# A recommender tower on one core: layers behind the fills, and the last gather's rows fetched one by one by SyncE

## The chip, the core and the metric

The kernel runs on one core of a Trainium2 chip. The time is the device time of one execution in microseconds, as the median of several runs. Five engines share the core: TensorE (PE) multiplies matrices, VectorE (DVE), ScalarE (ACT) and GpSimd (POOL) work on elements, and SyncE (SP) issues transfers. Each works through a list of its own and waits for the others at semaphores.

## What is computed

For each of 512 samples the reference looks up 32 rows of 256 numbers, one in each of 32 tables (1000, 1250 or 12500 rows), takes the dot products of all pairs of rows, adds 16 dense features, and puts this through three dense layers:

```python
e = stack([tbl_f[ids[:, f]] for f in range(32)], axis=1)        # [512, 32, 256]
z = einsum('bnd,bmd->bnm', e, e)[:, iu, ju]                     # 496 pairs, i < j
h = concatenate([z, dense_ctx], axis=1)                         # [512, 512]
h = maximum(h @ W_top1 + b_top1, 0)                             # [512, 512]
h = maximum(h @ W_top2 + b_top2, 0)                             # [512, 256]
y = h @ W_top3                                                  # [512, 1]
```

All of it is float32.

## The kernel before

The samples are worked on in 16 batches of 32, and the dense layers in 4 blocks of 128 samples, that is 4 batches.

**Look-ups.** Six of the small tables are looked up by TensorE: one-hot matrices (VectorE makes them from the row numbers) are multiplied with the tables, which SyncE loads in pieces of 256 KB and ScalarE and VectorE split into a high and a low part (lines 391 to 404, 475 to 493, 585 to 605). That fills the first 73 us. The result is kept in SBUF (`kept`) and copied into each batch's operand `xt` later.

**Gathers.** The other 26 tables' rows come by 104 indirect gathers that GpSimd issues (line 379), each 128 rows of 1 KB into one of 14 places of `rows`. A gather holds 4 fields of 32 samples. Thirteen of them serve two batches.

**Fills.** TensorE transposes one or two gathers into one of three PSUM banks (a "fill", `fill`, lines 607 to 621), and ScalarE or VectorE copies the bank into `xt` (`take_xt`). There are 57 fills. The first 20 stand between the look-ups; the table `FILLS_IN` (line 68) gives the number of the others in each of 15 rounds. Before it refills a place of `rows`, GpSimd waits for the transposes of what was there and, for fills of the rounds, for the first half of the dot products of the round after (lines 369 to 375).

**Rounds.** Round r begins with the dot products of batch r (`dots`, two halves, line 648). ScalarE and VectorE move the products out of PSUM into `pairs` (`move`), and SyncE copies a few rows of `pairs` to other partitions ("sides", `place_sides`, line 341), for a whole block at once, and for the last block by batch. Layer 1 of a block needs all of its pairs and its sides (`pairs_complete`, line 659). The tables `LAYER1_IN`, `LAYER2_IN` and `LAYER3_IN` (lines 71 to 75) say in which round which part of a layer stands. On TensorE a round is: products, layer 2, layer 3, layer 1, then the fills. In the last round (14), flips 0 and 1 and turn 0 stand ahead of the last two fills.

**The last block.** Its layer 1 goes by batch and with the operands exchanged (`flip`, line 683: 24 matmuls that put samples on the partitions), and is then turned back by a transpose (`turn`, line 693) from a copy that ScalarE or VectorE makes (`copy_flipped`); `relu_turned` makes `h1` of it. After the last batch's products come flip 2, layer 2 of block 2, turn 1, flip 3, layer 3 of block 2, turns 2 and 3, and layers 2 and 3 of the last block.

**SyncE's list.** First tables and row numbers. The loads of tables 2 to 5 wait each until TensorE has used the piece that was there (`chunk_used`, line 316). Then come six parts of `w1`, each behind a wait for a fill (line 334), then `w2`, then the sides and dense features of each block (lines 344 to 356), and the output. Every engine's list is worked through in order, so what stands behind a wait waits too.

Each matmul of float32 operands of layers 1 to 3, of the products and of the flips shows as two records in the trace; a transpose is one.

Of the kernel before, what the change touches and what calls it, by code (L numbers as in the profile page):

```python
# [13 lines left out]
P = 128  # L14
# [56 lines left out]
LAYER1_IN = {5: (0, [0, 1, 2]), 6: (0, [3, 4, 5]), 7: (0, [6, 7]), 9: (1, [0, 1, 2]), 10: (1, [3, 4, 5]),  # L71
             11: (1, [6, 7]), 13: (2, [0, 1, 2, 3]), 14: (2, [4, 5, 6, 7])}
RELU1_IN = {7: 0, 11: 1, 14: 2}
LAYER2_IN = {8: 0, 12: 1}
LAYER3_IN = {9: 0, 13: 1}
# [5 lines left out]
def build_tower(nc, table, first_ids, ids, small_tables, small_ids, dense, w1, w2, b2, w3, out):  # L81
# [14 lines left out]
    with ExitStack() as ctx:  # L96
# [25 lines left out]
        rows = sb("rows", [P, ROWS, D])  # L122

# [47 lines left out]
        gathered = [sem(f"gathered{n}") for n in range(ROWS)]  # L171
        transposed = sem("transposed")
# [126 lines left out]
        def _(sp):  # L299
# [5 lines left out]

            for k in range(LOOKED_UP):
# [6 lines left out]
                for c in range(0, CHUNKS, 2):  # L313
# [4 lines left out]
                    if k == 0 and c == 0:  # L318
# [25 lines left out]
            for b in range(NB):  # L344
# [17 lines left out]
        def _(pool):  # L362
# [5 lines left out]
            for f in range(NF):  # L368
# [15 lines left out]
        def _(dve):  # L384
# [62 lines left out]
            for r in range(ROUNDS):  # L447
                if r:
                    move(r - 1)
                for n in KEPT_IN.get(r, ()):  # L450
                    take_kept(n)
                for f in fills_in(r):
                    if f == NF - 2:

                        move(NM - 2)
                        copy_flipped(1)
                    take_xt(f)
            move(NM - 1)
            copy_flipped(2)
            dve.wait_ge(biases_in, 32)  # L460
            dve.wait_ge(l2_done, (NB - 1) * N2)
            for k in range(N2):
                nc.vector.tensor_scalar(h2[:, k, :], l2_ps[k], b2_sb[:, k:k + 1], 0.0,
                                        ALU.add, ALU.max).then_inc(h2_ready, 1)
# [7 lines left out]
        def _(act):  # L472
# [83 lines left out]
            for r in range(ROUNDS):  # L556
# [4 lines left out]
                if r in LAYER2_IN:  # L561
                    relu2(LAYER2_IN[r], l2_ps, range(N2))
                if r in LAYER3_IN:
                    keep_y(LAYER3_IN[r], l3_ps)
# [286 lines left out]
```

## Time and profile before

| | us |
|---|---|
| runs | 208.24, 209.06, 209.98; median 209.06 |
| the profiled execution's own time | 208.16 |
| its span, first to last instruction | 206.3 |
| busy: TensorE | 164.3 (80%) |
| busy: GpSimd | 102.9 (50%) |
| busy: VectorE | 88.9 (43%) |
| busy: ScalarE | 72.2 (35%) |

Busy time is what the profile counts as an engine's own instructions. The issue of a transfer by SyncE is not counted as busy, but its timeline shows it. The chain of waits that ended last is on TensorE for 56% of the span. The arrow in a row names what ended an engine's idle time; "issue" means that nothing the profile shows ended it, "remote" a release whose source the profile does not know.

### The profile page before, as it was taken

What the parts mean: (1) busy time and instruction counts of PE and PEld (TensorE: products, weight loads), DVE (VectorE), ACT (ScalarE), POOL (GpSimd) and SP (SyncE); (2) the same over time, 40 slices, a digit from 0 to 9 for tenths busy, and PEclk for the clock granted to TensorE, in tenths of its full rate; (3) what the DMA queues carried; (4) which work ended last, traced back from release to release, by engine and by line L of the source; (5) the groups of instructions that cost most, each with busy time, mean ns of one, the idle gap of its engine ahead of it and who ended that gap; (6) DMA issues with size and microseconds to landing.
All of it is one profiled execution on the core that took longest, in us unless ns stands there. A gap on an engine that the chain in (4) does not pass through costs nothing.

```text
span 206.3 us, 4579 instructions
## 1 busy us (share of the span) xinstructions
PE 164.3 (80%) x1862; PEld 142.7 (69%) x1862; DVE 88.9 (43%) x287; ACT 72.2 (35%) x178; POOL 102.9 (50%) x110
## 2 busy tenths in 40 slices
PE   7999976999499658948989289578956689389895
PEld 7888844888288557837878189468944589279774
DVE  3999033860193035566509207060655014063440
ACT  3457353912295053332330404140233031034331
POOL 1877774787387560555465732735527434600000
PEclk9999995799889955996999859958999679969999
DMA  5999563865266451132232320313113221300000
GB/s 160 266 372 371 181 191 104 305 206 161 76 230 206 151 214 45 54 100 68 74 84 73 102 68 24 111 54 111 52 54 93 70 76 39 105 15 3 6 5 0
DMA packets 11518, 24.15 MB, mean 117 GB/s; under 512 B 3061, under 2 KB 3537, under 8 KB 11498
## 3 DMA queue, kind: packets, MB, share of 16 engines
q0 software_dynamic: 4992, 13.64, 21.7%
q1 hardware_dynamic: 6362, 9.97, 14.9%
q8 instruction: 15, 0.25, 0.5%
q10 hardware_dynamic: 144, 0.26, 0.4%
q14 instruction: 5, 0.04, 0.1%
HBM read 23.74 MB, written 0.00 MB: 115 GB/s over the span
## 4 chain that ended last, share of the span: by engine, by line
PE 56%; another core or an unknown queue 19%; issue 11%; ACT 8%; DVE 5%; POOL 0%; POOLq 0%; ACTq 0%
PE bank L648 21%; PE bank L600 12%; PE xt_ps L620 6%; PE bank L654 6%; PE bank L710 4%; ACT xt L498 3%; PE bank L683 3%; PE xt_ps L738 2%; ACT kept L493 2%; ACT high L486 1%; DVE low L403 1%; DVE one_hot L398 1%; PE bank L718 1%; PE xt_ps L710 1%
## 5 line engine op out<-in xcount | busy, mean ns | idle before, releaser
L379 POOL DMA_INDIRECT rows<-table,row_ids x104 | 102.2, 983 | 75.8 <-PE bank L648 31.2
L648 PE MATMUL bank<-xt 128*64 128x64 f32 x1024 | 47.5, 251 | 27.8 <-issue 17.5
L648 PEld LDWEIGHTS bank<-xt 128*64 128x64 f32 x1024 | 42.2, 163 | 34.1 <-issue 22.6
L498 ACT COPY xt<-xt_ps 128x512 f32<-128x512 f32 (+1 forms) x44 | 22.9, 560 | 65.9 <-remote 37.8
L409 DVE COPY xt<-xt_ps 128x512 f32<-128x512 f32 (+1 forms) x13 | 8.2, 630 | 63.0 <-PE xt_ps L620 40.2
L620 PE MATMUL xt_ps<-ident,rows 128*128 128x128 f32 x208 | 29.5, 287 | 5.3 <-issue 5.2
L600 PE MATMUL bank<-one_hot,high 128*128 128x512 f32 x96 | 29.4, 426 | 3.2 <-issue 3.1
L398 DVE TENSOR_SCALAR one_hot<-small_ids_sb,first_sb 128x512 fp32r<-128x512 int32 x48 | 21.4, 486 | 23.3 <-remote 15.2
L620 PEld LDWEIGHTS xt_ps<-ident,rows 128*128 128x128 f32 x208 | 25.4, 149 | 7.0 <-issue 5.6
L600 PE MATMUL bank<-one_hot,low 128*128 128x512 f32 x96 | 27.7, 408 | 1.4 <-issue 1.4
L430 DVE COPY pairs<-bank 32x48 f32<-32x48 f32 x138 | 27.9, 202 | 2.2
L600 PEld LDWEIGHTS bank<-one_hot,high 128*128 128x128 f32 x96 | 18.6, 201 | 9.0 <-issue 5.7
L600 PEld LDWEIGHTS bank<-one_hot,low 128*128 128x128 f32 x96 | 19.5, 203 | 5.7 <-issue 1.2
L654 PE MATMUL bank<-pairs,w_sb 128*128 128x128 f32 x144 | 20.1, 299 | 0.0
L654 PEld LDWEIGHTS bank<-pairs,w_sb 128*128 128x128 f32 x144 | 18.6, 210 | 1.1 <-issue 0.7
L403 DVE TENSOR_TENSOR low<-small_sb,high 128x512 fp32r<-128x512 f32 x24 | 16.4, 685 | 0.6 <-issue 0.3
L493 ACT COPY kept<-bank 128x512 f32<-128x512 f32 x11 | 11.5, 1151 | 13.6 <-remote 11.6
L486 ACT CAST high<-small_sb 128x512 fp32r<-128x512 f32 x23 | 13.7, 632 | 5.5 <-DMA small_sb<-small_tables 4.5
L426 DVE COPY pairs<-bank 14x104 f32<-14x104 f32 x46 | 11.7, 254 | 7.6 <-PE bank L648 7.2
L519 ACT COPY pairs<-bank 32x48 f32<-32x48 f32 x54 | 10.3, 192 | 0.8
L710 PE MATMUL bank<-h,w_sb 128*128 128x128 f32 x48 | 7.9, 331 | 0.0
L710 PEld LDWEIGHTS bank<-h,w_sb 128*128 128x128 f32 x48 | 7.2, 238 | 0.4 <-issue 0.2
(39 smaller groups left out, 53.2 us busy)
## 6 DMA issues: line engine op xcount, KB each, us to landing
small_sb<-small_tables SPq DMA_DIRECT2D x23, 256.0 KB
rows<-table,row_ids POOLq DMA_INDIRECT x104
w_sb<-w SPq DMA_DIRECT2D x6, 256.0 KB
small_ids_sb<-small_ids SPq DMA_DIRECT2D x5, 256.0 KB
w_sb<-w SPq DMA_DIRECT2D x1, 512.0 KB
small_ids_sb<-small_ids ACTq DMA_DIRECT2D x1, 256.0 KB
small_sb<-small_tables SPq DMA_DIRECT2D x2, 128.0 KB, 3.6
ids_sb<-ids SPq DMA_DIRECT2D x1, 100.0 KB
```

What stands on the lines that cost most here:

```text
L379: nc.gpsimd.indirect_dma_start(rows[:, i % ROWS, :], None, table, bass.IndirectOffsetOnAxis(ap=row_ids[:, i:i + 1], axis=0)).then_inc(gath ...
L398: nc.vector.tensor_scalar(one_hot[:, i % ONE_HOTS, :], small_ids_sb[:, k % TABLE_IDS, :], chunk_rows_sb[:, c:c + 1], None, ALU.is_equal).t ...
L403: nc.vector.tensor_tensor(low[:, k, c - 1:c + 1, :], small_sb[:, k, c - 1:c + 1, :], high[:, k, c - 1:c + 1, :], ALU.subtract).then_inc(lo ...
L430: done = nc.vector.tensor_copy(to, source)
L486: nc.scalar.copy(high[:, k, c:c + 2, :], small_sb[:, k, c:c + 2, :]).then_inc(high_ready, 1)
L493: nc.scalar.copy(kept[:, c, :, k], banks[FOUND_BANKS[k][c]][:]).then_inc(found_kept, 1)
L498: nc.scalar.copy(*fill_parts(f)).then_inc(xt_act, 1)
L600: last = nc.tensor.matmul(banks[FOUND_BANKS[k][d]][:], part[:, k % TABLES, c, d * P:(d + 1) * P], one_hot[:, i % ONE_HOTS, :], start=(c == ...
L620: last = nc.tensor.transpose(to, rows[:, i % ROWS, c * P:(c + 1) * P], ident[:])
L648: done = nc.tensor.matmul(dots_ps[n % 2][quads, g, :], x, x, start=(c == 0), stop=(c == DC - 1))
L654: done = nc.tensor.matmul(to, w1_sb[:, j, n * P:(n + 1) * P], own_pairs[:, b % 2, j, :], start=(j == 0), stop=(j == JJ - 1))
L710: done = nc.tensor.matmul(to[n], w2_sb[:, k, n * P:(n + 1) * P], h1[:, b % 2, k, :], start=(k == 0), stop=(k == N1 - 1))
```

## The change

On TensorE a round becomes: products, fills, layer 2, layer 3, layer 1. The tables are called `LAYER1_BEHIND`, `LAYER2_BEHIND` and `LAYER3_BEHIND`, and all their entries are a round earlier, but for layer 3 of block 2, which is new in the table, and the split of block 2's layer 1 (five and three halves instead of four and four). ScalarE's relus and copies of y keep their rounds.

In round 14 flip 0, layer 2 of block 2 and turn 0 stand ahead of all four fills, and flip 1 goes behind the last batch's products. Flip 3 is cut in two around turn 2. Layer 2 of the last block is computed for the first 96 samples around turn 3, and for the last 32 behind it.

The last gather (number 103) is no longer GpSimd's. SyncE loads each of its 128 row numbers from `row_ids` into a register and issues a transfer of that row of 1 KB into a buffer of its own, `last_rows`. The rows are spread over SyncE's list: two behind each of the 16 pieces of tables 2 to 5, five behind each of six parts of `w1`, 20 behind `w2`, and 46 behind the sides of block 0.

```diff
-LAYER1_IN = {5: (0, [0, 1, 2]), 6: (0, [3, 4, 5]), 7: (0, [6, 7]), 9: (1, [0, 1, 2]), 10: (1, [3, 4, 5]),
-             11: (1, [6, 7]), 13: (2, [0, 1, 2, 3]), 14: (2, [4, 5, 6, 7])}
+LAYER1_BEHIND = {4: (0, [0, 1, 2]), 5: (0, [3, 4, 5]), 6: (0, [6, 7]), 8: (1, [0, 1, 2]), 9: (1, [3, 4, 5]),
+                 10: (1, [6, 7]), 12: (2, [0, 1, 2, 3, 4]), 13: (2, [5, 6, 7])}
...
-LAYER2_IN = {8: 0, 12: 1}
-LAYER3_IN = {9: 0, 13: 1}
+LAYER2_BEHIND = {7: 0, 11: 1}
+RELU2_IN = {8: 0, 12: 1}
+LAYER3_BEHIND = {8: 0, 12: 1, 14: 2}
+Y_IN = {9: 0, 13: 1}
+
+ROWS_BY_SP = {"tables": 2, "weights": 5, "behind weights": 20, "behind block 0": 46}
...
+            fetched = iter(range(P))
+
+            def fetch_rows(count):
+
+                for p in itertools.islice(fetched, count):
+                    row = sp.value_load(row_ids[p:p + 1, NG - 1:NG], min_val=0, max_val=table.shape[0] - 1)
+                    sp.dma_start(last_rows[p:p + 1, :], table[bass.ds(row, 1), :]).then_inc(last_gathered, 16)
...
+                    if k >= TABLES:
+                        if k == TABLES and c == 0:
+                            sp.wait_ge(ids_ready, 2)
+                        fetch_rows(ROWS_BY_SP["tables"])
...
                 sp.dma_start(w1_sb[:, j, :], w1[:, j, :]).then_inc(w1_in, 16)
+                fetch_rows(ROWS_BY_SP["weights"])
             sp.dma_start(w2_sb[:], w2).then_inc(w2_in, 16)
+            fetch_rows(ROWS_BY_SP["behind weights"])
...
                     place_sides(b, slice(0, BLOCK), sides_in[b])
+                    if b == 0:
+                        fetch_rows(ROWS_BY_SP["behind block 0"])
...
-            for f in range(NF):
+            for f in range(NF - 1):
...
-                    pe.wait_ge(gathered[i % ROWS], 16 * (i // ROWS + 1))
+                    if i < NG - 1:
+                        pe.wait_ge(gathered[i % ROWS], 16 * (i // ROWS + 1))
+                    else:
+                        pe.wait_ge(last_gathered, 16 * P)
...
+            def last_layer2(n, samples):
+                for k in range(N1):
+                    done = nc.tensor.matmul(last_l2_ps[n][:, samples], w2_sb[:, k, n * P:(n + 1) * P],
+                                            h1[:, (NB - 1) % 2, k, samples], start=(k == 0), stop=(k == N1 - 1))
+                return done
...
             for r in range(ROUNDS):
                 dots(2 * r)
                 dots(2 * r + 1)
-                if r in LAYER2_IN:
-                    layer2_of(LAYER2_IN[r])
-                if r in LAYER3_IN:
-                    layer3(LAYER3_IN[r], l3_ps)
-                if r in LAYER1_IN:
-                    b, halves = LAYER1_IN[r]
+                if r == ROUNDS - 1:
+                    flip(0)
+                    layer2_of(NB - 2)
+                    turn(0)
+                for f in fills_in(r):
+                    fill(f)
+                if r in LAYER2_BEHIND:
+                    layer2_of(LAYER2_BEHIND[r])
+                if r in LAYER3_BEHIND:
+                    layer3(LAYER3_BEHIND[r], l3_ps)
+                if r in LAYER1_BEHIND:
+                    b, halves = LAYER1_BEHIND[r]
                     for i in halves:
                         layer1_half(b, i)
-                for f in fills_in(r):
-                    if f == NF - 2:
-
-                        flip(0)
-                        flip(1)
-                        turn(0)
-                    fill(f)
             for half in (2 * NM - 2, 2 * NM - 1):
                 dots(half)
+            flip(1)
             flip(2)
-            layer2_of(NB - 2)
             turn(1)
-            flip(3)
-            layer3(NB - 2, l3_ps)
+            flip_ready(3)
+            flip_chunks(3, range(JJ // 2))
             turn(2)
+            flip_chunks(3, range(JJ // 2, JJ))
+            early = slice(0, (BATCHES - 1) * SAMPLES)
+            late = slice((BATCHES - 1) * SAMPLES, BLOCK)
+
+            pe.wait_ge(last_h1_act, len(TURNED_BY_ACT) - 1)
+            pe.wait_ge(last_h1_dve, BATCHES - len(TURNED_BY_ACT))
+            last_layer2(0, early)
             turn(3)
-
+            last_layer2(1, early)
             pe.wait_ge(last_h1_act, len(TURNED_BY_ACT))
-            pe.wait_ge(last_h1_dve, BATCHES - len(TURNED_BY_ACT))
             for n in range(N2):
-                for k in range(N1):
-                    layer2(NB - 1, n, k, last_l2_ps)
+                last_layer2(n, late).then_inc(l2_done, 1)
             layer3(NB - 1, last_l3_ps)
```

Three places show how it moves instructions. The first is TensorE's list of the kernel before from round 13's products to the last batch's (line 648 is the products, 718 layer 3, 654 layer 1, 620 the fills' transposes, 683 the flips, 693 a turn):

```order
L648 MATMUL bank<-xt 64x64 x32
L718 MATMUL bank<-h,w_sb 1x128 x2
L654 MATMUL bank<-pairs,w_sb 128x128 x12
L620 MATMUL xt_ps<-ident,rows 128x128 x12
L620 MATMUL xt_ps<-ident,rows 128x2x64 x2
L648 MATMUL bank<-xt 64x64 x32
L654 MATMUL bank<-pairs,w_sb 128x128 x12
L620 MATMUL xt_ps<-ident,rows 128x128 x8
L683 MATMUL bank<-w_sb,pairs 32x128 x48
L693 MATMUL bank<-ident,flipped 128x128
L620 MATMUL xt_ps<-ident,rows 128x128 x4
```

Two lots of 12 layer-1 matmuls stand there, each ahead of fills, and the second is in round 14.

The same stretch of TensorE's list in the change (674 is the products, 646 the fills, 680 layer 1, 716 the flips, 744 layer 2, 727 a turn, 758 layer 3):

```order
L674 MATMUL bank<-xt 64x64 x32
L646 MATMUL xt_ps<-ident,rows 128x128 x12
L646 MATMUL xt_ps<-ident,rows 128x2x64 x2
L680 MATMUL bank<-pairs,w_sb 128x128 x9
L674 MATMUL bank<-xt 64x64 x32
L716 MATMUL bank<-w_sb,pairs 32x128 x24
L744 MATMUL bank<-h,w_sb 128x128 x8
L727 MATMUL bank<-ident,flipped 128x128
L646 MATMUL xt_ps<-ident,rows 128x128 x10
L646 MATMUL xt_ps<-ident,last_rows 128x128 x2
L758 MATMUL bank<-h,w_sb 1x128 x2
```

Nine layer-1 matmuls are left in round 13, behind the fills, and none in round 14, where one flip and layer 2 stand between the products and the fills.

The third is SyncE's list in the change, from one piece of a table (line 338) to the next (319 and 320 are the two lines of `fetch_rows`; the plain ISA rows are register instructions); in the kernel before, the two loads of pieces follow each other:

```order
L338 DMA small_sb<-small_tables 128x512
L319 TENSOR_LOAD row_ids
L319 ISA x2
L320 ISA
L320 DMA last_rows<-table 1x256
```

Between two pieces this sequence for a row stands twice; behind `w2` it stands 20 times and behind the sides of block 0 46 times.

## Rows read from the trace of the kernel before

**Rows 1.** The page's first line and TensorE's busy time.

```profile
span 206.3 us, 4579 instructions
...
PE 164.3 (80%) x1862; PEld 142.7 (69%) x1862; DVE 88.9 (43%) x287; ACT 72.2 (35%) x178; POOL 102.9 (50%) x110
```

**Rows 2.** Waits: engine and line, released by; us in total, times, longest us.

```profile
POOL rows L379 <- PE bank L648: 31.2, 10, 5.3
...
PE bank L648 <- ACT xt L498: 5.8, 5, 2.7
```

**Rows 3.** Timeline of GpSimd, one run of gathers: start us, us, instruction, idle before.

```profile
109.47 0.95 POOL L379 DMA_INDIRECT rows<-table,row_ids  x1 [2.04 <-PE bank L648]
...
117.05 0.95 POOL L379 DMA_INDIRECT rows<-table,row_ids  x1 [0.30 <-issue]
```

**Rows 4.** Timeline of TensorE beside that run.

```profile
113.80 0.32 PE L648 MATMUL bank<-xt 128*64 128x64 f32 x3 [0.46 <-issue]
115.22 0.35 PE L648 MATMUL bank<-xt 128*64 128x64 f32 x3 [1.10 <-issue]
...
119.55 1.77 PE L648 MATMUL bank<-xt 128*64 128x64 f32 x28 [0.45 <-issue]
```

**Rows 5.** Timeline of GpSimd, the last run of gathers (98 to 103).

```profile
172.24 0.94 POOL L379 DMA_INDIRECT rows<-table,row_ids  x1 [5.10 <-PE bank L648]
173.48 0.95 POOL L379 DMA_INDIRECT rows<-table,row_ids  x1 [0.30 <-issue]
...
178.48 0.95 POOL L379 DMA_INDIRECT rows<-table,row_ids  x1 [0.30 <-issue]
```

**Rows 6.** Timeline of TensorE from round 13's layer 1 to the end.

```profile
172.85 2.94 PE L654 MATMUL bank<-pairs,w_sb 128*128 128x128 f32 x24
175.63 1.47 PE L620 MATMUL xt_ps<-ident,rows 128*128 128x128 f32 x12
180.82 0.44 PE L620 MATMUL xt_ps<-ident,rows 128*128 128x128 f32 x2 [3.72 <-issue]
181.83 3.54 PE L648 MATMUL bank<-xt 128*64 128x64 f32 x64 [0.57 <-ACT xt L498]
185.30 2.94 PE L654 MATMUL bank<-pairs,w_sb 128*128 128x128 f32 x24
...
193.13 2.08 PE L648 MATMUL bank<-xt 128*64 128x64 f32 x64 [0.57 <-ACT xt L498]
195.15 1.52 PE L683 MATMUL bank<-w_sb,pairs 128*32 128x128 f32 x48
196.60 2.05 PE L710 MATMUL bank<-h,w_sb 128*128 128x128 f32 x16
...
203.85 0.60 PE L718 MATMUL xt_ps<-h,w_sb 128*1 128x128 f32 x4 [0.44 <-DVE h L468]
```

**Rows 7.** Timeline of ScalarE, the copies of round 13's fills.

```profile
180.18 1.59 ACT L498 COPY xt<-xt_ps 128x512 f32<-128x512 f32 x3 [6.97 <-remote]
```

**Rows 8.** Timeline of SyncE (its issues), from the weights on.

```profile
56.60 16.46 SPq L335 DMA_DIRECT2D w_sb<-w  x6
73.10 0.43 SPq L336 DMA_DIRECT2D w_sb<-w  x1
96.23 1.43 SPq L341 DMA_DIRECT2D pairs<-pairs  x2
...
126.26 1.29 SPq L341 DMA_DIRECT2D pairs<-pairs  x2
...
204.77 0.25 SPq L358 DMA_DIRECT2D out<-y  x1
```

**Rows 9.** VectorE's smallest instruction: line, form, duration ns min/median/max, start.

```profile
L388 DVE CUSTOM_DVE_ANT_0 row_ids<-first_sb x1: 161/161/161, 4.7 to 4.7; 128x8 uint16<-128x8 uint16 x1
```

**Rows 10.** Timeline of TensorE, layer 1 of block 0 and the products of batch 8.

```profile
102.55 2.27 PE L654 MATMUL bank<-pairs,w_sb 128*128 128x128 f32 x18
...
125.22 2.08 PE L648 MATMUL bank<-xt 128*64 128x64 f32 x64
```

More of the change, by code:

```diff
@@ L1 @@
+import itertools
 from contextlib import ExitStack
@@ L122, in build_tower @@
         rows = sb("rows", [P, ROWS, D])
+        last_rows = sb("last_rows", [P, D])
         xt = sb("xt", [P, KEEP, DC, SAMPLES, N_FIELDS])
@@ L171, in build_tower @@
         gathered = [sem(f"gathered{n}") for n in range(ROWS)]
+        last_gathered = sem("last_gathered")
         transposed = sem("transposed")
@@ L451, in _ @@
                     take_kept(n)
+                if r == ROUNDS - 1:
+                    move(NM - 2)
+                    dve.wait_ge(biases_in, 32)
+                    dve.wait_ge(l2_done, (NB - 1) * N2)
+                    for k in range(N2):
+                        nc.vector.tensor_scalar(h2[:, k, :], l2_ps[k], b2_sb[:, k:k + 1], 0.0,
+                                                ALU.add, ALU.max).then_inc(h2_ready, 1)
                 for f in fills_in(r):
-                    if f == NF - 2:
-                        move(NM - 2)
-                        copy_flipped(1)
                     take_xt(f)
             move(NM - 1)
+            copy_flipped(1)
             copy_flipped(2)
[L460 to L464, printed above, removed]
             dve.wait_ge(turned, 3)
@@ L560, in _ @@
                     take_kept(n)
-                if r in LAYER2_IN:
-                    relu2(LAYER2_IN[r], l2_ps, range(N2))
-                if r in LAYER3_IN:
-                    keep_y(LAYER3_IN[r], l3_ps)
+                if r in RELU2_IN:
+                    relu2(RELU2_IN[r], l2_ps, range(N2))
+                if r in Y_IN:
+                    keep_y(Y_IN[r], l3_ps)
                 if r in RELU1_IN:
@@ L567, in _ @@
                     relu1(b, banks[4 if b % 2 == 0 else 0][:].rearrange("p (k m) -> p k m", k=N1))
+                if r == ROUNDS - 1:
+                    copy_flipped(0)
+                    move(NM - 2)
+                    relu_turned(0)
                 for f in fills_in(r):
-                    if f == NF - 2:
-                        move(NM - 2)
-                        copy_flipped(0)
-                        relu_turned(0)
                     take_xt(f)
+            keep_y(NB - 2, l3_ps)
             move(NM - 1)
@@ L577, in _ @@
             copy_flipped(3)
-            keep_y(NB - 2, l3_ps)
             relu_turned(3)
@@ L615, in fill @@
                 for t, i in enumerate(fill_gathers(f)):
-                    pe.wait_ge(gathered[i % ROWS], 16 * (i // ROWS + 1))
+                    if i < NG - 1:
+                        pe.wait_ge(gathered[i % ROWS], 16 * (i // ROWS + 1))
+                    else:
+                        pe.wait_ge(last_gathered, 16 * P)
+                    of = rows[:, i % ROWS] if i < NG - 1 else last_rows
                     for c in range(DC):
@@ L619, in fill @@
                         to = shared_places(f)[:, c] if shared(f) else xt_ps[f % 3][:, at:at + P]
-                        last = nc.tensor.transpose(to, rows[:, i % ROWS, c * P:(c + 1) * P], ident[:])
+                        last = nc.tensor.transpose(to, of[:, c * P:(c + 1) * P], ident[:])
                 last.then_inc(transposed, 1)
@@ L663, in pairs_complete, with flip_ready @@
                 pe.wait_ge(sides_in[b], 16 * len(SIDE_PLACES))
-            def flip(m):
+            def flip_ready(m):
                 b = NB - 1
@@ L680, in flip, with flip_chunks @@
                     pe.wait_ge(last_h1_act, 1)
-                for j in range(JJ):
+            def flip(m):
+                flip_ready(m)
+                flip_chunks(m, range(JJ))
+            def flip_chunks(m, chunks):
+                b = NB - 1
+                for j in chunks:
                     for q in range(QUADS):
@@ L685, in flip @@
                                                 w1_sb[:, j, q * P:(q + 1) * P], start=(j == 0), stop=(j == JJ - 1))
-                done.then_inc(flip_done, 1)
+                if chunks[-1] == JJ - 1:
+                    done.then_inc(flip_done, 1)
             def turn(m):
```

4 lines of the change are left out of this document (1 added, 3 removed).

## The prediction

> **What bounds the kernel now.** I read the page first [rows 1]: TensorE is busy for 164.3 us of a span of 206.3, so four fifths of the time are its own work and some 40 us are stops. The waits come next [rows 2]. GpSimd waits 31.2 us for TensorE's dot products (it may issue a gather only when the first half of a later batch's products is done), and TensorE waits 5.8 us for ScalarE's copies out of PSUM, in 5 places. Neither engine is full, and each waits for the other in turn, so the rounds have to be read one by one.
>
> The timelines of one round show how they hang together. After batch 6's products GpSimd issues seven gathers in a row, from 109.47 to 118.00 us [rows 3]. TensorE is in the middle of batch 7's products, and in the same stretch its rows thin out to three matmuls after a gap of about 1.1 us; at 119.55, 1.55 us after the last gather is issued, it runs 28 at full pace [rows 4]. The last batches repeat it: GpSimd issues gathers 98 to 103, six of them, from 172.24 to 179.43 [rows 5]. TensorE's record has the four fills of batch 14 at 175.63 and 180.82 [rows 6], but the copies that need them start at 180.18 after 6.97 us of idleness [rows 7], 0.75 us after the last gather is issued; then come the products of batch 14 at 181.83. What makes TensorE slow beside a run of gathers no row tells. What the rows give is a rule of thumb: a round's next products come about 0.75 to 1.7 us after the last gather of the run, or after TensorE's own work where that is longer. From 185 us on there are no gathers, and TensorE's work alone sets the end.
>
> SyncE has room. After the second weight load at 73.10 it issues nothing until block 0's sides at 96.23, and then nothing until block 1's at 126.26 [rows 8].
>
> **The change, part by part.** All times are of the profiled execution, 208.16 us, 0.9 below the median of 209.06.
>
> *One gather fewer on GpSimd.* The last run has five gathers instead of six. A gather takes 1.25 us from start to start [rows 5]; the run ends at 178.18. Other runs keep their lengths.
>
> *Fills ahead of layers.* In round 13 the fills now follow the products at once and 9 of layer 1's matmuls stand behind them. The copies are made while TensorE still has layer 1, and the products of batch 14 wait only for the run's end: 178.18 + 0.75 = 178.93 instead of 181.83, **2.9 us** less. Work that covers the fills' copy: 9 matmuls, 18 records at 0.12 us (24 take 2.94 in [rows 6]), 2.2 us against a copy of 0.6.
>
> *Round 14.* Before, from the end of batch 14's products (185.37) to the last batch's (193.13): 7.76 us [rows 6]. In the change 12 layer-1 matmuls have moved a round ahead and flip 1 behind the last products, while layer 2 of block 2 moved in. Now flip 0 takes 1.5 (one flip is the 48 records at 195.15), layer 2 2.0, the turn 0.1, six gathers' transposes 1.5 (as at 175.63), the last copy 0.6 under layer 3: 5.7. **2.1 us** less.
>
> *The tail.* Before, from 195.2 to layer 3 at 203.85: 8.65 us. Now flips 1 and 2 at 3.0, flip 3 at 1.5, three turns 0.3, the early 96 samples of layer 2 at three quarters of 2.05, 1.55, the late 32 at one quarter to one half, 0.5 to 1.0, a relu 0.4: 7.3 to 7.8, and no wait for flip 3's sides, which now has 3.1 us. **1.0 us** less.
>
> *Rounds 10 to 12.* The three other waits for ScalarE's copies are 5.8 less the two of 0.57 before the last two batches [rows 2, 6], 4.7 us. Where GpSimd's run ends later than TensorE's work, hiding the copy gives nothing. I take **1.5** of it; the bounds are 0 and 4.7.
>
> *Block 0's layer 1 a round sooner.* Nine matmuls, 18 records of 2.27 us in [rows 10], move from round 5 into round 4, where the run of gathers is short and TensorE's own work sets the pace: plus 2.2, of which some 0.7 comes back in round 7, where layer 2 replaces layer 1. **1.5 us** more; bounds 0 and 2.2.
>
> Sum: -2.9 - 2.1 - 1.0 - 1.5 + 1.5 = **-6.0**, or 202.2 in the profile and 203.1 as the median. With the bounds (for the first term at least the 1.25 of the gather; for the second 1 to 3, the third 0.5 to 1.5) the gain is between 0.5 and 12 us.
>
> *The 128 rows on SyncE.* Each row is a register load, three register instructions and a DMA of one partition. A DMA issue on SyncE takes 0.25 us for the one-partition store and 0.72 for the sides' [rows 8]. No row shows a register load of a word in SBUF. From below it is nothing; from above it is the 1.5 us between the store's issue and the end of the span [rows 1, 8], in which a whole transfer is made and waited for. The nearest is VectorE's smallest instruction, which reads and writes 8 columns of SBUF in 0.16 us [rows 9]. With four steps of 0.04 (the gap between issues in rows 8) a row costs r = 0.16 + 0.25 + 0.16 = **0.57 us**; bounds 0.3 and 2.2. Until block 0's sides SyncE has, from 56.6, the last piece's issue, its two rows, 50 rows more and seven weight loads of 0.47 with their gaps: 56.6 + 0.4 + 3.3 + 52r against 96.2 us. That holds up to r = 0.69. Block 1's sides can go out at max(96.2, 60.3 + 52r) + 1.9 + 46r (1.9 for block 0's sides); with 3 us to land they have to be there when round 8's layer 1 begins, about 1.5 + 1.7 after the products that end at 127.3 [rows 10], 130.5. That holds up to r = 0.67. So at 0.57 the fetches cost nothing: what hides them is SyncE's idle time, and every DMA that waits behind them (small tables from 10 us on, six parts of w1, w2, the sides of blocks 0 and 1) keeps its time. In the table phase two rows take 1.1 us of the 1.8 between chunks. Without that cover TensorE stands still at layer 1, in order, with the products behind it and GpSimd's gathers behind those: each 0.1 us of r over 0.67 costs 9.8 us.
>
> The Trainium skill ("DMA: Bandwidth & Descriptors", section on latency and other measured facts) gives a floor of about 600 ns for a tensor_load. By it, an estimate, r would be 0.6 + 0.25 + 0.16 = 1.0 and the kernel would take about 235 us; no row here shows it.
>
> **The rivals.**
>
> *SyncE is late.* The place is layer 1 of blocks 0 and 1, the point r = 0.67. At r = 0.8 block 1's sides land at 62.2 + 78.4 + 3 = 143.6, 13.1 late: 216 us. At 1.1 they land at 173.0, 42.5 late: 245. For it: the bounds of r reach to 2.2, and the margin over 0.57 is small. Against it: every short row of the sequencers is under 0.3. Chance 0.25, of it 0.10 up to 219 us and 0.15 beyond. The floor that the Trainium skill states ("DMA: Bandwidth & Descriptors", latency and other measured facts) would lead here.
>
> *The gathers' runs set the pace.* If products after a run come late whatever stands before them, the first term is only 1.25, rounds 10 to 12 give nothing and the early layer costs its 2.2: 1.25 + 1.0 + 0.5 - 2.2 is 0.5 less, 207 to 211 us. For it: 31.2 us of mutual waits [rows 2]. Against: there are no gathers after 179 us, where half of the gain lies. Chance 0.16.
>
> *The row fetches disturb TensorE as the gathers seem to.* Then the thinned stretches between 10 and 126 us grow; two more of some 5 us would give 213 us. Against it: nothing in rows 3 and 4 ties SyncE's DMAs to them. Chance 0.04.
>
> **The numbers.** The forecast has 0.55: 203 us, its own range 199.5 to 207. A measurement can tell about 1% from no change, 2.1 us. Up to 219 us the range takes in the second rival, the third and the near part of the first; 0.15 lies beyond and some 0.03 below 199.5. Faster by over 1% (under 207.0): 0.55 and a little of the second rival, 0.56; within: 0.16; slower: 0.28.
>
> **What would show it.** In the changed kernel's profile: SyncE's register loads and row issues, 128 of each, at 0.57 us a row, done before 126 us; no wait of TensorE before layer 1 of blocks 0 and 1; products of batch 14 within 1 us of the last gather; 5.7 us from them to the last products; 7.5 us from there to layer 3. A row of 0.7 us or more, or sides of block 1 after 131 us, makes the forecast wrong; so do products of batch 14 that still start 2 us or more after the last gather.

## The result: the row fetches make SyncE late, and the kernel takes 283 us

The changed kernel takes 283.18 us (median of ten runs, 280.44 to 285.75), the kernel before, measured beside it, 208.94 (ten runs, 207.55 to 210.53). The ratio is 1.354, with a 95% interval of 1.348 to 1.359. The prediction had 203 us and a range up to 219. Some executions take over 1.5% more than the fastest of the same kernel; the ratios here and below leave them out, so they can differ a little from the quotient of the medians.

The page of the changed kernel, its profiled execution being 284.25 us. The first part is busy time by engine; the last two lines are the chain that ended last, by engine and by line. They answer to [rows 1]:

```profile
span 282.3 us, 5379 instructions
...
PE 167.8 (59%) x1878; PEld 145.0 (51%) x1878; DVE 90.1 (32%) x287; ACT 73.9 (26%) x178; POOL 102.6 (36%) x109
...
SPq 39%; PE 34%; issue 21%; DMA 2%; ACT 2%; DVE 0%; POOL 0%; POOLq 0%
SPq L319 23%; SPq L320 14%; PE bank L622 9%; PE bank L674 8%; PE xt_ps L646 6%; PE bank L680 5%; PE xt_ps L778 1%; PE bank L716 1%; PE bank L744 1%; PE xt_ps L751 1%; DMA pairs<-pairs 1%; DMA small_sb<-small_tables 1%; ACT kept L516 1%; SPq L363 1%; SPq L338 1%
```

TensorE's own work has hardly grown (164.3 to 167.8 us), so the 76 us more of span are stops. SyncE's queue (SPq), which does no arithmetic, has 39% of the chain, and nearly all of it lies on the two lines of `fetch_rows` (319 and 320). The waits (engine and line, released by; us in total, times, longest) answer to [rows 2]:

```profile
POOL rows L403 <- PE bank L674: 111.2, 12, 44.7
...
PE bank L680 <- DMA pairs<-pairs: 75.1, 2, 40.2
ACT high L509 <- DMA small_sb<-small_tables: 31.8, 16, 4.0
```

The second row is new: TensorE stands in front of layer 1 (line 680) for 75.1 us in two waits for the sides, against none before. The difference of the medians is 74.2 us. GpSimd's wait for the products grows by 80 us (31.2 to 111.2), but it is a consequence: its gathers wait for products that stand behind that layer 1. The two waits in TensorE's timeline:

```profile
144.30 3.75 PE L680 MATMUL bank<-pairs,w_sb 128*128 128x128 f32 x18 [40.22 <-DMA pairs<-pairs]
...
212.16 3.94 PE L680 MATMUL bank<-pairs,w_sb 128*128 128x128 f32 x18 [34.85 <-DMA pairs<-pairs]
```

They are the first layer-1 matmuls of block 0 and of block 1. SyncE's timeline (start, us, issue, how many) shows why their sides were late; it answers to [rows 8]:

```profile
73.77 0.37 SPq L355 DMA_DIRECT2D w_sb<-w  x1
...
117.17 24.11 SPq L320 DMA_DIRECT2D last_rows<-table  x20
141.39 1.47 SPq L363 DMA_DIRECT2D pairs<-pairs  x2
144.16 65.00 SPq L320 DMA_DIRECT2D last_rows<-table  x46
209.26 1.37 SPq L363 DMA_DIRECT2D pairs<-pairs  x2
```

Each span runs from the first issue to the end of the last, so 20 rows are 19 steps and one issue. The 20 take 24.11 us, 1.26 a step, while TensorE stands still and no gather runs. The 46 take 65.00, 1.44 a step, but they are of two kinds. The timeline of the end of that stretch, behind the last gather of the run (which ends at 182.6):

```profile
184.98 24.17 SPq L320 DMA_DIRECT2D last_rows<-table  x20
```

These 20 again take 1.26 us a step; the 26 before them, most of them beside gathers, take 1.57 (from 144.16 to 184.98). Block 0's sides go out at 141.39 instead of 96.23, block 1's at 209.26 instead of 126.26. The lines of `fetch_rows` by operation (count; duration in ns, least, median and most; first and last start) show what a row consists of:

```profile
L319 SPq TENSOR_LOAD <-row_ids x128: 2/492/782, 10.9 to 208.0; - x128
L319 SPq FUSED_REGOPS  x128: 3/152/706, 11.4 to 208.5; - x128
L319 SPq SEQ_ASSERT  x128: 3/18/705, 11.7 to 208.7; - x128
...
L320 SPq DMA_DIRECT2D last_rows<-table x128: 2/255/1090, 12.3 to 208.9; - x128
```

The issue is the 0.25 us of the prediction. The load of one number into a register has a median of 0.49 us where the prediction took 0.16, and its neighbour 0.15 where it took 0.04. The two instructions of line 320 that are left out here add 0.04 and 0.03; with the gaps a row is 1.26 us.

### The profile page after: what moved, and what is told of

Read it like the earlier page. It is cut to its first block, busy times and chain, and to the rows that moved or that the text cites. A ratio compares the mean times of both kernels' runs of the same rounds, so it can differ in the third digit from the quotient of the medians.

```text
span 282.3 us, 5379 instructions
## 1 busy us (share of the span) xinstructions
PE 167.8 (59%) x1878; PEld 145.0 (51%) x1878; DVE 90.1 (32%) x287; ACT 73.9 (26%) x178; POOL 102.6 (36%) x109
## 4 chain that ended last, share of the span: by engine, by line
SPq 39%; PE 34%; issue 21%; DMA 2%; ACT 2%; DVE 0%; POOL 0%; POOLq 0%
SPq L319 23%; SPq L320 14%; PE bank L622 9%; PE bank L674 8%; PE xt_ps L646 6%; PE bank L680 5%; PE xt_ps L778 1%; PE bank L716 1%; PE bank L744 1%; PE xt_ps L751 1%; DMA pairs<-pairs 1%; DMA small_sb<-small_tables 1%; ACT kept L516 1%; SPq L363 1%; SPq L338 1%
## 5 line engine op out<-in xcount | busy, mean ns | idle before, releaser
L403 POOL DMA_INDIRECT rows<-table,row_ids x103 | 101.9, 990 | 155.1 <-PE bank L674 111.2
L680 PE MATMUL bank<-pairs,w_sb 128*128 128x128 f32 x144 | 20.9, 308 | 75.1 <-DMA pairs<-pairs 75.1
L680 PEld LDWEIGHTS bank<-pairs,w_sb 128*128 128x128 f32 x144 | 20.1, 224 | 75.8 <-issue 75.8
L674 PE MATMUL bank<-xt 128*64 128x64 f32 x1024 | 44.1, 236 | 23.3 <-issue 21.8
L674 PEld LDWEIGHTS bank<-xt 128*64 128x64 f32 x1024 | 39.0, 148 | 28.5 <-issue 25.8
L646 PE MATMUL xt_ps<-ident,rows 128*128 128x128 f32 x206 | 32.9, 315 | 6.5 <-issue 3.3
L646 PEld LDWEIGHTS xt_ps<-ident,rows 128*128 128x128 f32 x206 | 27.2, 162 | 10.1 <-issue 4.9
L622 PE MATMUL bank<-one_hot,low 128*128 128x512 f32 x96 | 28.4, 419 | 0.1
L509 ACT CAST high<-small_sb 128x512 fp32r<-128x512 f32 x23 | 14.3, 620 | 39.6 <-DMA small_sb<-small_tables 31.8
L716 PE MATMUL bank<-w_sb,pairs 128*32 128x128 f32 x192 | 6.8, 296 | 0.2 <-DMA pairs<-pairs 0.2
L716 PEld LDWEIGHTS bank<-w_sb,pairs 128*32 128x32 f32 x192 | 5.7, 120 | 0.8 <-issue 0.4
```

Source lines behind the costliest of these rows:

```text
L403: nc.gpsimd.indirect_dma_start(rows[:, i % ROWS, :], None, table, bass.IndirectOffsetOnAxis(ap=row_ids[:, i:i + 1], axis=0)).then_inc(gath ...
L622: last = nc.tensor.matmul(banks[FOUND_BANKS[k][d]][:], part[:, k % TABLES, c, d * P:(d + 1) * P], one_hot[:, i % ONE_HOTS, :], start=(c == ...
L646: last = nc.tensor.transpose(to, of[:, c * P:(c + 1) * P], ident[:])
L674: done = nc.tensor.matmul(dots_ps[n % 2][quads, g, :], x, x, start=(c == 0), stop=(c == DC - 1))
L680: done = nc.tensor.matmul(to, w1_sb[:, j, n * P:(n + 1) * P], own_pairs[:, b % 2, j, :], start=(j == 0), stop=(j == JJ - 1))
L716: done = nc.tensor.matmul(flip_ps[m][Q * q:Q * (q + 1), :], own_pairs[:, b % 2, j, m * SAMPLES:(m + 1) * SAMPLES], w1_sb[:, j, q * P:(q + ...
```

## Experiments

Every ratio is to runs of the kernel before on the same chip, made beside the variant's. Different variants ran on different chips.

**The order alone.** The changed order of layers and fills; the last gather is GpSimd's again, and SyncE fetches no row.

```diff
-                        fetch_rows(ROWS_BY_SP["tables"])
+                        pass
...
-            for f in range(NF - 1):
+            for f in range(NF):
```

> The changed kernel with the last gather back on GpSimd and no rows on SyncE; all the rest of the change stays. Theory A (SyncE is late: a row costs about 1.4 us and the sides of blocks 0 and 1 stand behind the rows) expects all of the 74 us to be gone: by the prediction's terms without the gather's 1.25 to 2.9 us, 203 to 207 us. Theory B (the new order on TensorE costs time by itself) expects over 213 us.

Measured: 203.98 us against 204.21, ratio 1.002 (0.998 to 1.006). The reordering as a whole brings nothing and costs nothing; all of the loss is in the row fetches.

**The rows alone.** The kernel before with `fetch_rows` at the same four places.

```diff
+                fetch_rows(ROWS_BY_SP["weights"])
             sp.dma_start(w2_sb[:], w2).then_inc(w2_in, 16)
+            fetch_rows(ROWS_BY_SP["behind weights"])
```

> The kernel before, with only the 128 row fetches on SyncE in place of the last gather, at the same places of its list as in the change. Theory A expects block 1's sides at about 209 us again and, from layer 1 of block 1 (139 us in the kernel before) to the end, the old 67 us: 278 to 284 us. Theory B expects well under 270, since the old order on TensorE is kept.

Measured: 272.0 us, ratio 1.340 (1.331 to 1.350), nearly the whole loss in the old order, but below the 278 to 284 us that had been expected. SyncE's timeline, and below it the waits:

```profile
139.43 62.17 SPq L318 DMA_DIRECT2D last_rows<-table  x46
201.70 1.37 SPq L361 DMA_DIRECT2D pairs<-pairs  x2
```

```profile
PE bank L680 <- DMA pairs<-pairs: 64.3, 2, 37.2
```

The same two waits, 10.8 us shorter in all. This isn't because layer 1 stands a round later here: TensorE comes to layer 1 of block 1 at the same time as in the changed kernel (177.5 and 177.3 us). SyncE is earlier: it issues the first part of `w1` at 68.40 instead of 73.77, the 46 rows take 2.8 us less, and block 1's sides go out at 201.70 instead of 209.26. Why the rows among the tables took less is not shown, nor what the earlier layers cost by themselves once SyncE is late.

**The same 128 transfers without the register.** Each row's transfer is issued one by one at the same places, from a row number known when the kernel is built; the rows are therefore other rows.

```diff
-                    row = sp.value_load(row_ids[p:p + 1, NG - 1:NG], ...)
-                    sp.dma_start(last_rows[p:p + 1, :], table[bass.ds(row, 1), :])...
+                    sp.dma_start(last_rows[p:p + 1, :], table[937 * p:937 * p + 1, :])...
```

> The changed kernel with 128 one-row transfers at the same places, but of fixed rows: no register load, no register arithmetic, no bounds check (the rows fetched are not those that the samples ask for). Theory A, in the form that the register load and what follows it are the cost: a row costs 0.3 to 0.5 us, under the 0.67 from which SyncE is late, so 201 to 205 us. If the one-row issue is itself the larger part (0.9 us or more), 235 us or more. If 128 small transfers in flight disturb TensorE (the prediction's fourth case), 208 to 215 with short issues.

Measured: 202.69 us, ratio 0.993 (0.987 to 0.999). SyncE's timeline:

```profile
75.33 5.68 SPq L319 DMA_DIRECT2D last_rows<-table  x20
...
96.63 13.74 SPq L319 DMA_DIRECT2D last_rows<-table  x46
124.92 1.30 SPq L362 DMA_DIRECT2D pairs<-pairs  x2
```

0.28 and 0.30 us a row, and the sides are on time. Both 128 transfers of 1 KB and the place where they stand are harmless; the register load and what belongs to it carry the loss.

**One transfer of 128 KB.** Behind `w2` SyncE loads rows 0 to 127 of the table into `last_rows` at once (other data again), and nothing one by one.

```diff
+            sp.dma_start(last_rows[:], table[0:P, :]).then_inc(last_gathered, 16)
```

> The changed kernel with the 128 rows fetched by one plain transfer of 128 KB behind w2 (rows 0 to 127 of the table, not those asked for). It shows the change without any cost on SyncE. The prediction's sum for the rest holds if this is 202 to 204 us; against the run with the last gather on GpSimd it gives the worth of one gather fewer: 1.2 to 2.9 us. If runs of gathers set the pace whatever the order, 206 to 209.

Measured: 201.66 us, ratio 0.992 (0.987 to 0.997). This is what the change could have reached if the last gather had come by a cheap way: 0.8% less than before, some 1.6 us, and 1.0% or 2 us less than the order alone, which has one gather more on GpSimd and no such transfer.

**Half of the rows.** 64 rows one by one (1, 3, 9 and 21 at the four places), the other partitions filled by one transfer of other rows.

```diff
-ROWS_BY_SP = {"tables": 2, "weights": 5, "behind weights": 20, "behind block 0": 46}
+ROWS_BY_SP = {"tables": 1, "weights": 3, "behind weights": 9, "behind block 0": 21}
```

> The changed kernel with 64 rows fetched one by one instead of 128 (1 behind a table piece, 3 behind a part of w1, 9 behind w2, 21 behind block 0's sides); the other 64 partitions get rows 0 to 63 of the table in one transfer, so these hold other data. Theory A (SyncE's list is late, and only what exceeds its idle time costs): a row at 1.24 us, 1.41 beside gathers, so the six parts of w1 end near 90 us, block 0's sides go out near 101, block 1's at 103 + 21 x 1.41 = 133 and land near 136, 5 us behind their use at 130.5. The time is 204 to 212 us, ratio 0.99 to 1.03. Rival B (each row costs something everywhere, through the queues or TensorE, in proportion to the rows): half of the 74 us, ratio 1.15 to 1.2.

Measured: 209.63 us, ratio 1.019 (1.008 to 1.029), inside what the first theory gave and far from the second. The wait, though, isn't where the theory had put it. SyncE's timeline, and below it TensorE's first layer-1 matmuls of block 0 and of block 1:

```profile
88.92 11.86 SPq L320 DMA_DIRECT2D last_rows<-table  x9
100.89 1.44 SPq L364 DMA_DIRECT2D pairs<-pairs  x2
103.63 29.46 SPq L320 DMA_DIRECT2D last_rows<-table  x21
133.20 1.37 SPq L364 DMA_DIRECT2D pairs<-pairs  x2
```

```profile
103.78 3.87 PE L681 MATMUL bank<-pairs,w_sb 128*128 128x128 f32 x18 [4.11 <-DMA pairs<-pairs]
...
136.88 2.27 PE L681 MATMUL bank<-pairs,w_sb 128*128 128x128 f32 x18
```

Against the variant with one transfer (0.992) half of the rows cost 2.7%, some 5.5 us, and all of them 36%, some 75 us: what counts is only what is left over once SyncE's idle time is used up. TensorE waits once at layer 1, for block 0's sides, 4.11 us. They go out at 100.89 and are used 2.9 us later, as block 1's were in the changed kernel (209.26 to 212.16). Block 1's go out at 133.20, so by the same 2.9 us they are there at 136.1, and TensorE, itself later by the first wait, comes to them at 136.88 and doesn't wait. The expectation had block 1's sides 5 us late and no wait for block 0's. So the mechanism, in order and at layer 1, is the one that was expected, but that the time came out inside the range is in part luck.

**What the runs of gathers cost.** The order alone, with gathers 50 to 103 left out; TensorE transposes old rows instead.

```diff
+                    if i >= 50:
+                        continue
```

> The run with the last gather on GpSimd (order of the change, no rows on SyncE), with gathers 50 to 103 left out: the fills transpose what lies in the row buffers, so the output is not the reference's. GpSimd issues nothing after some 78 us. Theory C (a run of gathers slows TensorE and its end sets the next products) expects the thin stretches after 80 us to go, and with them some 25 to 35 us: 168 to 180 us. The rival, theory D (the thin stretches are TensorE's own, whatever GpSimd does), expects them to stay and 195 us or more.

Measured: 169.5 us, ratio 0.816 (0.806 to 0.825): 39 us less. From 80 us on the products, thinned in [rows 4], now always run through. TensorE's timeline of rounds 13 and 14 without gathers, and below it the same rounds in the order alone, with them:

```profile
146.72 2.09 PE L668 MATMUL bank<-xt 128*64 128x64 f32 x64
148.74 1.52 PE L710 MATMUL bank<-w_sb,pairs 128*32 128x128 f32 x48
150.18 2.05 PE L738 MATMUL bank<-h,w_sb 128*128 128x128 f32 x16
...
154.46 2.09 PE L668 MATMUL bank<-xt 128*64 128x64 f32 x64
```

```profile
174.16 0.80 PE L665 MATMUL bank<-xt 128*64 128x64 f32 x19
...
178.85 2.40 PE L665 MATMUL bank<-xt 128*64 128x64 f32 x39 [0.45 <-issue]
181.18 2.79 PE L707 MATMUL bank<-w_sb,pairs 128*32 128x128 f32 x48
183.90 2.51 PE L735 MATMUL bank<-h,w_sb 128*128 128x128 f32 x16
...
188.63 2.08 PE L665 MATMUL bank<-xt 128*64 128x64 f32 x64
```

The 64 products take 2.09 us without gathers and 7.1 beside them. (Flip 0 behind them takes 1.52 and 2.79; the gathers have ended by then, and this is the granted clock's, see below.) This run takes away both the waits for rows and a slowing of TensorE by the gathers themselves, if there is one; the next run separates them.

**More places for gathered rows.** The order alone with 30 places from gather 48 on, so that GpSimd may run far ahead and no longer waits for products.

```diff
-                    if e >= EARLY:
-                        pool.wait_ge(dots_half_done, round_of(e) + 2)
+                    h = before_in(i)
+                    if h is not None:
+                        pool.wait_ge(transposed, next(e for e in range(f) if h in fill_gathers(e)) + 1)
```

> The run with the last gather on GpSimd, with 30 row places from gather 48 on (16 of them in small_sb, which is free once the look-ups are done) and without GpSimd's waits for the first half of later products. GpSimd can then run its gathers 46 to 103 almost without a pause, some 73 to 145 us. Complete and as the reference asks. Theory C in its strict form (TensorE hardly works beside gathers) expects no gain: 200 to 206 us, the stop only moved. If the mutual waits cost the time and not the gathers' presence, TensorE is free from 145 us on and the time is 180 to 195.

Measured: 221.16 us, ratio 1.062 (1.052 to 1.072), slower though GpSimd no longer waits for products, and outside both expectations (200 to 206 and 180 to 195 us). GpSimd issues 22 gathers without a stop from 67.36 to 95.14, and beside them and just behind TensorE's timeline reads:

```profile
74.36 1.35 PE L686 MATMUL bank<-xt 128*64 128x64 f32 x39 [1.03 <-ACT kept L531]
...
86.21 0.48 PE L686 MATMUL bank<-xt 128*64 128x64 f32 x3 [2.42 <-issue]
...
96.07 0.27 PE L686 MATMUL bank<-xt 128*64 128x64 f32 x1 [2.54 <-issue]
```

These are the 64 products of one batch, which need no row that is still to come, and late in the run they advance by one to three matmuls after each gap of 2.4 us, more slowly the longer the run is. So while a run of gathers is issued TensorE issues slowly, whether it waits for rows or not. The 31.2 us of waits in [rows 2] are by this not simply waste: without them there were fewer pauses between gathers, and in the pauses TensorE works. What in the chip couples the two is not shown by any run here.

**The tail, and the last gather issued early.** Three variants: the last gather issued by GpSimd ahead of gather 50 into `last_rows` in the changed order; the order alone with the tail of the kernel before (flip 3 whole, turns 2 and 3, layer 2 in one piece); and both together. A fourth puts the early gather alone into the kernel before.

```diff
+                if f == 27:
+                    nc.gpsimd.indirect_dma_start(last_rows[:], None, table, ...).then_inc(last_gathered, 16)
...
-            last_layer2(0, early)
             turn(3)
-            last_layer2(1, early)
             for n in range(N2):
-                last_layer2(n, late).then_inc(l2_done, 1)
+                last_layer2(n, slice(0, BLOCK)).then_inc(l2_done, 1)
```

> The order of the change, with the last gather issued by GpSimd as one gather into last_rows, ahead of gather 50, in a place where GpSimd idles for 5 us; SyncE fetches no rows. Complete and as the reference asks. Theory C expects what the run with one plain transfer had, 0.8% below the kernel before (ratio 0.988 to 0.996), since the last run of gathers is one shorter and the early one is hidden. If one gather fewer in the last run is worth nothing, 1.00.

> The run with the last gather on GpSimd, and behind the last batch's products flip 3 in one piece, turns 2 and 3, and the last block's layer 2 in one piece for all 128 samples, as before the change. In the trace of that run the stretch from the last products to layer 3 took 9.4 us, in the kernel before 8.65: theory E (the cut into 96 and 32 samples costs more in extra weight loads than it hides) expects this run 0.5 to 1.0 us faster than it, ratio 0.995 to 1.0 against the kernel before; the rival, as the prediction had it, expects it 1.0 us slower, ratio 1.003 to 1.009.

> The changed order, the last gather issued by GpSimd long ahead (before gather 50) into last_rows, no row on SyncE, and the tail of the kernel before (flip 3 whole, then turns 2 and 3, then layer 2 of the last block whole). Theory C (the runs of gathers set the pace of the rounds, TensorE's own work that behind them) and E (the cut tail costs weight loads): the last run is 1.25 us shorter and the tail 1.0 us shorter than in the changed order alone: 0.98 of before, range 0.97 to 0.99. Rival: the early gather only lengthens another run and the tail is a matter of noise: 1.00.

> The kernel before in its own order, with only the last gather issued by GpSimd ahead of gather 50 into a buffer of its own. Theory C: the last run has five gathers, so batch 14's products come 1.25 us sooner, and the gather adds 1.25 us to a run in the table phase or in round 1, where it may or may not be covered: ratio 0.990 to 1.000. If the order of the layers is what carries a gain, this stays at 1.000 and the run beside it in the new order is lower by 1.5% or more.

| | us | ratio (95%) |
|---|---|---|
| changed order, early gather | 207.37 | 0.988 (0.976 to 1.000) |
| changed order, old tail | 206.03 | 0.983 (0.971 to 0.996) |
| changed order, early gather, old tail | 202.01 | 0.983 (0.974 to 0.991) |
| kernel before, early gather | 207.00 | 1.010 (1.004 to 1.015) |

Two of the four lie outside what was expected: the old tail gained more (0.983 for 0.995 to 1.0), and the early gather in the kernel before lost (1.010 for 0.990 to 1.000). The early gather is worth nothing: alone it makes the kernel before about 1% slower, and beside the old tail it leaves the ratio where it was. It only moves one gather from the last run into an earlier one. The old tail is better than the new one. Its end in the timelines, first with the new tail (the order alone), then with the old one:

```profile
196.86 2.76 PE L742 MATMUL xt_ps<-h,w_sb 128*128 128x96 f32 x24
200.07 0.60 PE L749 MATMUL xt_ps<-h,w_sb 128*1 128x128 f32 x4 [0.44 <-DVE h L485]
```

```profile
197.89 2.05 PE L742 MATMUL xt_ps<-h,w_sb 128*128 128x128 f32 x16 [0.37 <-ACT h L552]
200.38 0.60 PE L749 MATMUL xt_ps<-h,w_sb 128*1 128x128 f32 x4 [0.44 <-DVE h L485]
```

The old tail's 16 records at 128 samples take 2.05 us, 0.128 each; the new one's 24 take 2.76, 0.115 each, although eight of them have 96 samples and 16 only 32. From the last products' end the new tail takes 9.4 us (190.7 to 200.07) and the old one 8.3 (192.1 to 200.38). That 1.1 us is half a per cent; the two ratios, from different chips, lie 1.9% apart, and the rest of that difference stays open. Changed order with the old tail, with or without the early gather, is the only version here that beats the kernel before by more than its interval with the right rows, by some 1.7%; that it is 2% or more is not shown.

**The kernel before once more,** for its trace on the same chip as the last ones.

> The kernel before, unchanged but for a comment, for its trace on the same chip as the two above. Expected: ratio 1.00, products of batch 14 ending near 6 us after the last gather, 7.8 us to the last batch's products, 8.7 us from their end to layer 3.

Measured: 206.46 us against 205.63, one run. From the last gather's end to the end of batch 14's products it has 5.5 us, from there to the last products 7.8, and from their end to layer 3 8.6, as the trace before has 5.9, 7.8 and 8.7. So these stages can be compared between chips to within some 0.4 us.

## Why the prediction was wrong, step by step

**The row on SyncE: the step that failed.** The prediction put r at 0.57 us, "nearest" to VectorE's 0.161 us instruction [rows 9]. It measures 1.26 us without gathers beside it, 1.57 in the stretch with them, and 1.44 over the 46. At 1.26 the load has 0.49, the register instructions and the assertion 0.24, the issue 0.25, and the rest is gaps. Of the 0.69 us that were missing the load has 0.33; the other 0.36 lie in the steps around it, which had 0.16 in all. The time of a VectorE instruction was no measure for a load into a register of SyncE, and no other row gave one. What the rows gave were the bounds 0.3 and 2.2, and four fifths of what lies between them are above the threshold of 0.67, so the chance of SyncE being late should have been well over 0.25. The Trainium skill ("DMA: Bandwidth & Descriptors", latency and other measured facts) states about 600 ns as the floor of a tensor_load. The trace has a median of 492 ns, below that floor but three times the 0.16 that was taken; the estimate from the page (r of 1.0, 235 us) was the better one, and still 48 us short.

**"At 0.57 the fetches cost nothing".** The mechanism was the right one: SyncE's idle time covers the rows up to a point, and beyond it layer 1 of blocks 0 and 1 waits in order. With fixed row numbers (0.30 us a row) the cost is nothing, with 64 rows TensorE waits 4.1 us. With 1.26 for the 52 rows ahead of block 0's sides and 1.44 for the 46 behind them, the prediction's own formula has block 1's sides out at 62.2 + 52 x 1.26 + 46 x 1.44 = 194.0 and landed 3 us later, 66 us late, which makes 270 us. Measured, they are out at 209.26 and used at 212.16, 82 us after the 130.5 at which they were due; that would make 285, and 283.2 was measured. So the last step, that the kernel is late by what the sides are late, holds, and the other 15 us are in SyncE's list ahead of them.

**The table phase, mis-sized.** "Two rows take 1.1 us of the 1.8 between chunks" took the 32 rows there for hidden. They are not: the first part of `w1` after the tables goes out at 73.77 instead of 56.60 [rows 8], 17 us later, and ScalarE waits 31.8 us for tables, against 4.5 before. The 1.8 stands in no row: in the kernel before, the four pieces of a table go out within 3.0 to 15.8 us. This is why the sides were issued some 15 us later than the formula with the measured r gives. The rival "SyncE is late" ended at r = 1.1 and 245 us; it named the place and the mechanism, and had too small an r as well.

**One gather fewer and fills ahead of layers, -2.9.** "Products of batch 14 within 1 us of the last gather" came true and more: in the changed kernel they begin before it.

```profile
256.36 0.80 PE L674 MATMUL bank<-xt 128*64 128x64 f32 x20
...
259.72 2.27 PE L674 MATMUL bank<-xt 128*64 128x64 f32 x42 [1.14 <-issue]
261.92 2.26 PE L716 MATMUL bank<-w_sb,pairs 128*32 128x128 f32 x48
...
268.38 2.08 PE L674 MATMUL bank<-xt 128*64 128x64 f32 x64
...
279.81 0.60 PE L758 MATMUL xt_ps<-h,w_sb 128*1 128x128 f32 x4 [0.44 <-DVE h L491]
```

But a start inside the run is worth little, as the products then creep: 20 at once, and 42 of the 64 only behind the last gather (issued from 257.58 to 258.53). What counts is their end. Before it lay 5.9 us behind the last gather's end, now 3.5: 2.5 us less, where the term had 1.65 beside the gather's 1.25. So this part came out larger than forecast; the gather itself, by the two runs that differ in it (0.992 and 1.002), is worth some 2 us and not 1.25.

**Round 14, -2.1.** Forecast 5.7 us from products to products, measured 6.4 in the changed kernel (262.0 to 268.38) and 7.4 in the order alone. Without gathers it is 5.7 (148.8 to 154.46), so the sum of the pieces was right, and their pace wrong. The windows (stretch, us, busy us of PE, PEld, DVE, ACT and POOL with instructions, granted clock, DMA share, GB/s), of the kernel before, then of the order alone:

```profile
183.00:185.30 2.30, 2.30 (x49) 2.23 (x45) 1.24 (x7) 0.00 (x0) 0.00 (x0) 0.55 0.02 3
185.30:193.10 7.80, 7.27 (x137) 6.66 (x133) 3.03 (x11) 3.55 (x13) 0.00 (x0) 1.00 0.02 4
```

```profile
179.00:181.00 2.00, 2.00 (x39) 2.00 (x39) 0.00 (x0) 0.52 (x1) 0.00 (x0) 0.50 0.00 0
181.00:184.00 3.00, 3.00 (x54) 2.33 (x50) 1.71 (x8) 0.00 (x0) 0.00 (x0) 0.50 0.02 5
...
186.00:188.60 2.60, 2.58 (x21) 1.82 (x19) 1.71 (x4) 1.28 (x4) 0.00 (x0) 1.00 0.03 6
```

In both kernels the granted clock goes to the lower level, 1.2 GHz (0.50), behind the stretch in which TensorE did little beside the gathers (busy 1.28 of the 5 us from 176 to 181 in the first, 2.38 of the 5 from 174 to 179 in the second). In the kernel before this hits only batch 14's products (3.54 instead of 2.08 us [rows 6]), and round 14 runs at 1.00. In the order alone the low level lasts on into round 14: flip 0 takes 2.79 instead of 1.52 us, layer 2 2.51 instead of 2.05. Of the 2.1 us, 0.4 are left in the order alone (7.8 to 7.4), 1.4 in the changed kernel.

**The tail, -1.0.** It became +0.7 (8.65 to 9.4): "the late 32 at one quarter to one half" charged by samples, 0.5 to 1.0 us, where a matmul record costs 0.115 to 0.14 us whether it has 32, 96 or 128 samples; 32 records at 3.9 us (1.13 and 2.76) replace 16 at 2.05.

**Rounds 10 to 12, -1.5, and block 0's layer, +1.5.** They were to cancel. From the first gather of round 1 to the last one's start the kernel before takes 95.4 us, and 94.0 when run again; the order alone takes 96.4:

```profile
80.27 0.94 POOL L397 DMA_INDIRECT rows<-table,row_ids  x1 [3.59 <-PE bank L665]
...
176.62 0.95 POOL L397 DMA_INDIRECT rows<-table,row_ids  x1 [0.30 <-issue]
```

By this the pair costs 1.0 to 2.4 us, but the measure is loose. The variant with one transfer has the same order and ran on the same chip, and from the first gather of round 1 (82.32) to gather 102 (175.41) it takes 93.1 us, where the order alone takes 95.1 (80.27 to 175.37): the end is the same and the start is not. So the price of the pair stays open. It fits the rival "the gathers' runs set the pace", in which hidden copies gain nothing and the early layer costs its 2.2, and the two runs on gathers above show that mechanism; the chance of 0.16 was too low for what is a second mechanism and not an alternative to the first. From the last gather's end on the order alone stands at -2.3, -0.4 and +0.7 us, and yet at a ratio of 1.002: about 2 us went ahead of that point, and no run here shows in which stage.

**Fetches disturb TensorE.** Not by their transfers: 128 transfers one by one at fixed rows leave the time at 0.993, as one transfer does at 0.992.

## What to carry to other kernels

A row whose number goes through a register of SyncE costs 1.26 us here, and 1.57 in a stretch with gathers, against 0.95 us for GpSimd's issue of a whole gather of 128 rows; a queue's idle time can take some tens of such rows, not 128, and everything that stands behind them in its list, small as it is, can stop the core. When an unknown price has a threshold between its bounds, the forecast belongs on the side of the threshold that most of the bounded interval lies on, or the list is to be laid out so that nothing urgent stands behind the unknown. Work moved beside a run of gathers may start much sooner and end only a little sooner, and splitting a small matmul by columns pays only where the cost is in the columns.

## What the runs showed of the hardware

- A load of one word of SBUF into a SyncE register has a median of 492 ns over 128 of them; the whole row of load, range check, address and issue is 1.26 us; with the address fixed it is 0.28 to 0.30.
- GpSimd's indirect gathers, issued in a row, slow the other queues: TensorE's products fall to one to three matmuls after each gap of 2.4 us late in a run of 22 gathers, and the whole kernel is 18% shorter (0.816) when the late gathers are left out. SyncE's rows go from 1.26 us to 1.57 in the stretch with gathers. Letting GpSimd run further ahead made the kernel 6% slower.
- The same layers cost more or less by where the granted clock falls: behind the crawl beside the gathers flip 0 ran at 0.50 in 2.79 us, without gathers at 1.00 in 1.52.
